# Two recurrences on one core: smaller output stores, and low parts of weights cut in other slots

**Profile.** The page is one execution under the profiler, slowest core; times in us unless marked ns, Lnnn a source line. Parts: engine busy times, 40 slices in busy tenths (PEclk is TensorE's granted clock), DMA queues, the critical chain, the costliest instruction groups (busy, mean ns, idle before and its releaser), DMA issues.

```text
span 344.8 us, 23481 instructions; the slowest of 8 cores (342.7 to 344.8 us)
## 1 busy us (share of the span) xinstructions
PE 334.3 (97%) x10140; PEld 313.7 (91%) x10140; DVE 262.0 (76%) x1295; ACT 248.1 (72%) x1172; POOL 121.2 (35%) x336
## 2 busy tenths in 40 slices
PE   7898989999999999999999999999999999999996
PEld 4557779999999999999999999999999999998884
DVE  3677889998889777777777777777777777677765
ACT  3247877777777777777777777777777777777742
POOL 2003533333443433443433443333343333344311
PEclk9999999999999999999999999999999999999999
DMA  7995000000101000000100000100000010001010
GB/s 164 341 288 191 4 2 5 8 34 5 34 4 38 4 34 6 34 6 6 35 4 34 8 34 4 37 5 34 4 35 8 4 35 6 35 4 35 4 35 32
DMA packets 5431, 14.12 MB, mean 41 GB/s; under 512 B 720, under 2 KB 976, under 8 KB 5328
## 3 DMA queue, kind: packets, MB, share of 16 engines
q1 hardware_dynamic: 5328, 12.62, 11.3%
HBM read 8.43 MB, written 4.19 MB: 37 GB/s over the span
## 4 chain that ended last, share of the span: by engine, by line
PE 89%; DVE 5%; ACT 3%; issue 1%; DMA 1%; DVEq 0%; ACTq 0%
PE acc L452 31%; PE acc L442 27%; PE acc L422 15%; PE acc L424 8%; PE acc L418 2%; PE acc L624 1%; DVE w_lo_in L880 1%; PE gate L346 1%; ACT h L713 1%; DMA small_in<-small 1%; DVE arg L940 1%; DVE z L927 1%; PE acc L346 1%; PE gate L390 1%; PE acc L366 0%
## 5 line engine op out<-in xcount | busy, mean ns | idle before, releaser
L927 DVE TENSOR_REDUCE z<-acc 128x32 f32<-128x64 f32 (+1 forms) x389 | 94.6, 244 | 65.2 <-PE acc L452 44.0
L422 PE MATMUL acc<-x_parts,w_hi_in 128*128 128x128 f16 (+1 forms) x752 | 112.0, 236 | 0.1
L442 PE MATMUL acc<-h_parts,w_in 128*128 128x16 f16 x2816 | 111.1, 169 | 0.6 <-ACT h_parts L752 0.6
L452 PE MATMUL acc<-h_parts,w_in 128*128 128x32 f16 x2816 | 108.5, 176 | 0.2
L1082 POOL TENSOR_TENSOR x_leaked<-h,leak 128x64 f32<-128x64 f32 x127 | 42.8, 337 | 173.8 <-DVE h_parts L948 173.8
L424 PE MATMUL acc<-x_parts,w_lo_in 128*128 128x64 f16 (+1 forms) x752 | 102.6, 201 | 0.0
L442 PEld LDWEIGHTS acc<-h_parts,w_in 128*128 128x128 f16 x2816 | 93.4, 96 | 4.7 <-DVE h_parts L956 1.9
L452 PEld LDWEIGHTS acc<-h_parts,w_in 128*128 128x128 f16 x2816 | 90.5, 96 | 0.6 <-DVE h_parts L948 0.3
L713 ACT ACTIVATE h<-arg 128x32 f32<-128x32 f32 x256 | 58.2, 232 | 17.9 <-DVE arg L940 1.8
L422 PEld LDWEIGHTS acc<-x_parts,w_hi_in 128*128 128x128 f16 x752 | 67.8, 97 | 2.2 <-issue 0.3
L709 ACT ACTIVATE gate<-z 128x32 f32<-128x32 f32 x256 | 51.0, 201 | 24.3 <-DVE z L927 4.6
(11 more groups left out here) (112 smaller groups left out, 315.0 us busy)
## 6 DMA issues: line engine op xcount, KB each, us to landing
out<-outs SPq DMA_DIRECT2D x15, 256.0 KB, 2.3
x_in<-x SPq DMA_DIRECT2D x5, 512.0 KB, 18.0
w_rec<-wh SPq DMA_DIRECT2D x4, 512.0 KB, 12.3
x_in<-x SPq DMA_DIRECT2D x6, 256.0 KB, 10.6
w_in<-wz SPq DMA_DIRECT2D x2, 512.0 KB, 6.5
w_in<-wx SPq DMA_DIRECT2D x2, 512.0 KB, 11.2
out<-outs SPq DMA_DIRECT2D x1, 192.0 KB, 1.8
out<-outs SPq DMA_DIRECT2D x1, 64.0 KB, 1.5
```

The source lines that it names most:

```text
L422: nc.tensor.matmul(acc, w_hi[layer][W_IN][:, k, cols], x_parts[:, :, :, k, :], start=False, stop=False, skip_group_check=True)
L442: mm = nc.tensor.matmul(acc[:, 0, at, :], w_rec(layer, step, 1)[:, k, g * P:(g + 1) * P], h_parts[layer][:, k, 0, :], start=first and step ...
L452: mm = nc.tensor.matmul(acc[:, :, at, :], w_rec(layer, step, 0)[:, k, g * P:(g + 1) * P], h_parts[layer][:, k, :, :], start=False, stop=k ...
L927: nc.vector.tensor_reduce(z[layer][:, of(ks), :], acc(chunk), AXIS.X, ALU.add).then_inc(z_made[layer], 1)
```

**Old kernel.**

- time, median of 3 runs: 347.3 us
- the profiled execution: time: 346.54 us
- its span, slowest core (all 8: 342.7 to 344.8): 344.8 us
- TensorE busy: 334.3 us (97%)
- VectorE busy: 262.0 us (76%)
- ScalarE busy: 248.1 us (72%)
- GpSimd busy: 121.2 us (35%)
- stores of eight steps: 15, 256 KB each, 2.3 us from issue to landing
- last two stores: 192 KB, 1.8 us, and 64 KB, 1.5 us

**Reference program.**

```python
# layer 0
gate  = sigmoid(h @ Wh.T + z_t @ Wz.T + b)
h_new = tanh(h * (1 - alpha) + gate * z_t)
# layer 1
next_h = tanh(x_t @ Wx + b + prev_h @ Wh)
# together
x = x + layer0(cond, x)
x = x + layer1(x, cond)
```

**Patch.**

- Outputs are stored two steps at a time (64 stores of 64 KB) and not eight.
- Low parts of layer 1's weights on VectorE. Input matrix: pieces 0, 2, 6 in slots 2, 3, 4 and a wide cut of 4 and 5 in slot 5; before, 0, 2, 4 in slots 2, 3, 4 and then 5 and 6 one by one in slot 5. Recurrent matrix: 8 and 10 in slot 6 and 12 in slot 7 as before; 14 at the very end of slot 7, and 15 in slot 8 between the gate's scan of layer 0 and the sum of layer 1; before, 14 and 15 in one wide cut in slot 7, ahead of the x piece.
- ScalarE loads the register of layer 1's unscale at the end of its extra work in slot 7, not ahead of it.
- Two zero products ahead of the product that sends the first peak of x are dropped, and the semaphore value that VectorE waits for goes from 14 to 13.

```diff
--- before.py
+++ after.py
@@ -46,6 +46,7 @@
 
 
 FIRST = 4
+STORE = 2
 FIRST_HALF_AT = 2, 3
 CHUNK_1_FROM = 3
 
@@ -55,9 +56,10 @@
 
 
 ROUNDS = (0, 1, 2, 1, 1, 1, 1, 1)
-CUTS = {2: (0,), 3: (2,), 4: (4,), 5: (5, 6), 6: (10,)}
-CUTS_BETWEEN = {6: 8, 7: 12}
-WIDE_CUTS = {7: 7}
+CUTS = {2: (0,), 3: (2,), 4: (6,), 6: (10,)}
+WIDE_CUTS = {5: 2}
+CUTS_BETWEEN = {6: 8, 7: 12, 8: 15}
+CUTS_LAST = {7: 14}
 POOL_CUTS = {2: 1, 3: 3, 4: 7, 5: 9, 6: 11, 7: 13}
 
 RESCALE = (28, 32)
@@ -300,7 +302,7 @@
             return sum(n // CUT_PIECES == which for at in places for n in at)
 
         def cuts_by_dve(which):
-            between = sum(n // CUT_PIECES == which for n in CUTS_BETWEEN.values())
+            between = sum(n // CUT_PIECES == which for n in (*CUTS_BETWEEN.values(), *CUTS_LAST.values()))
             return between + cuts_made(which, CUTS.values()) + sum(n // W_PIECES == which for n in WIDE_CUTS.values())
 
         def cuts_by_pool(which):
@@ -331,7 +333,7 @@
                     load_w(1, W_REC, wh1)
                 sp.dma_start(x_in[:, begin:end], x[:, begin:end]).then_inc(x_loaded[n], DMA_INC)
 
-            ends = [*range(0, T, 8), T - 2, T]
+            ends = range(0, T + 1, STORE)
             for begin, end in zip(ends, ends[1:]):
                 sp.wait_ge(out_made, end // PIECE)
                 if end == T:
@@ -553,7 +555,6 @@
                 pe.wait_ge(x_peak_part_made, n)
                 keep_warm(2)
             pe.wait_ge(root_made[IN0], 1)
-            keep_warm(2)
             send_first_x_peak()
             keep_warm(7)
             pe.wait_ge(scale_row_made[0], 1)
@@ -722,8 +723,6 @@
                         round_first(n)
                 if at == TAKE1:
                     load_x_scale(1, 0)
-                if at == SECOND_FROM + 2:
-                    load_unscale(1, 0)
                 for n in second_pieces(ROUNDS, at):
                     which, piece = divmod(n, W_PIECES)
                     if piece == 0:
@@ -732,6 +731,8 @@
                     round_w(1, which, piece, second_scale(which), W_PIECES)
                 if at + 1 in POOL_CUTS:
                     scale_for_pool(POOL_CUTS[at + 1])
+                if at == SECOND_FROM + 2:
+                    load_unscale(1, 0)
 
                 if at == EPOCH_TURN + 2:
                     load_x_scale(0, 1)
@@ -999,7 +1000,7 @@
             cut_first(0)
             for n in range(W_PIECES):
                 cut_w(0, W_REC, n, scales[0][0][:, C_REC:C_REC + 1], W_PIECES)
-            dve.wait_ge(warmed, 14)
+            dve.wait_ge(warmed, 13)
             for half in range(2):
                 nc.vector.memset(gate[half], 0.0).then_inc(gate_cleared, 1)
             for at, t, u, lots in slots():
@@ -1075,6 +1076,9 @@
                 cut_second(at)
                 for piece in pieces_of(at):
                     cut_piece(*piece)
+                if at in CUTS_LAST:
+                    which, n = divmod(CUTS_LAST[at], CUT_PIECES)
+                    cut_w(1, which, n, second_scale(which), CUT_PIECES)
 
         @block.gpsimd
         def _(pool):
```

**Estimate beforehand.** It took TensorE's entry into slot 9 as the bound: -0.3 (zero products) - 0.08 (slot 5) + 0.65 (slots 7 and 8), about +0.25 us, gave 347.5 us, 8 times in 10 between 346.5 and 348.2.

**Outcome.** New time over old: 1.0031, so close to no change.

The changed kernel took 347.98 us, the median of 15 runs (347.17 to 349.14). The kernel before took 346.99 us in its 15 runs of the same comparison (346.36 to 347.60). The ratio is 1.0031, with a 95% interval of 1.0020 to 1.0041: about 1.1 us slower, more than the noise. In two executions further down, one of a kernel with only the pieces moved (355.09 us) and one of the kernel before (351.91 us), the cores of a die had a mean clock down to 0.91; the ratios and the counts of cores leave them out.

A forecast was written before the change was run, and what follows sets the result against it.

The forecast's parts named there:

- likeliest case: Whole kernel: time within 0.2% of before, chance 0.63; faster by over 0.2% had 0.20, slower by over 0.2% had 0.17.
- The sign of its sum: Whole kernel: gains of 0.3 and 0.08 us against a loss of 0.65 us, about 0.25 us slower.
- What bounds the kernel: From slot 9 (about 50 us) to the last slots TensorE is full, so the moment it enters slot 9 counts.
- A scan 0.7 us earlier: Slots 7 and 8: with a narrow cut and earlier register load, the gate's scan starts near 48.1 us, not 48.79.
- layer 1's first product later: Slot 8: it waits for piece 15 behind the scan and starts at about 48.95 us, where it started at 48.12.
- 0.08 of slot 5: Slot 5: two cuts of 0.83 us become one wide one of 0.75 us, 0.08 us gained.
- TensorE's slack: Ahead of 49.70 us: only 0.28 us of slack, so TensorE enters slot 9 about 0.55 us later.
- VectorE's sums: Layer 1's first sums, behind its late first product, hold up the low state by another 0.1 us.
- Two zero products fewer, 0.3 us: Ahead of x's first peak: dropping two frees 0.5 us, but the peak is ready only at 18.94 us; 0.3 us gained.
- The clock: Slot 8: TensorE's microsecond of idleness could lower the clock and slow the kernel; similar gaps near 15 us left it at 1.00.
- The stores: Output stores: off the chain, and the last one stays 64 KB, so they change nothing.

**Why the prediction was partly right.**

It put the time at 347.5 us, within 346.5 and 348.2; 347.98 us is inside. Its likeliest case was no change that counts (0.63), with 0.17 for slower by over 0.2%; what came was slower by 0.31% (0.20% to 0.41%). The sign of its sum was right, the size too small: 0.25 us was forecast and 1.0 us measured. That the number still fits is in part luck. The forecast started from 347.3 us and the kernel before took 346.99 beside the changed one, which hides 0.3 us of the miss, and the sum had no term for the clock, which cost 0.42 us of the mean span.

The main cause of the slowdown is the low part of weight piece 15, cut in slot 8 behind the gate's scan. TensorE waits 1.21 us for it ahead of layer 1's first product, where it waited 0.17 us, and VectorE's sums then hold it up for 0.38 us more. With pieces 14 and 15 moved alone, in the kernel before, the kernel took 349.38 us beside 347.50 us, ratio 1.0055 (1.0041 to 1.0068), and both waits were there. Of the 1.21 us between the mean spans of the two traces, 0.66 is the later entry into slot 9 and 0.70 a lower clock (0.42 behind the wait, 0.28 earlier); the start gives back 0.15.

- **What bounds the kernel: right.** It said that only the entry into slot 9 counts, as TensorE is full from there on. At full clock, slot 9 to the last output took 292.26 us after and 292.28 before.
- **A scan 0.7 us earlier, but layer 1's first product later, as it waits for piece 15 behind that scan: the mechanism was right, the sum nearly.** From the scales (`set_bits`) on, that product was forecast 0.75 us later (0.83 less 0.08 of slot 5) and came 0.70 later (28.59 against 27.89 us); slot 9 was forecast 0.57 us later and came 0.66 later (30.56 against 29.90 us). Two terms were off, in opposite directions. The moved pieces alone, in the kernel before, cost 1.0 us, not 0.65: there the scan came 0.54 us earlier (28.02 us after the scales, where it was 28.56), not 0.7, and TensorE's slack gave nothing back, as it then waited 0.37 us for VectorE's sums where 0.1 was forecast. And the rest gained 0.41 us, not 0.08: with pieces 14 and 15 back in place the way from the scales to slot 9 took 29.49 us. Most of the extra came in slot 5, whose scan-to-scan time fell by 0.33 us: there the x piece behind the wide cut also ran faster, 0.38 us where it took 0.54.
- **Two zero products fewer, 0.3 us: right in kind, oversized.** The peak of x to the scales took 1.24 us on every core after; before it was 1.44 or 1.45 on six cores and 1.23 or 1.24 on two. On those two VectorE had waited 0.38 and 0.25 us for the last piece of x, so that the zero products had ended before the peak was there, and nothing was to be gained. The gain is 0.21 us on the six and 0.15 us in the mean.
- **The clock: the step that failed.** The prediction named a lower clock as a way to slower and set it aside, because a gap of the same length near 15 us had left the clock at 1.00. Here five of eight cores fell to 0.50 (1.2 GHz) around slot 9, after a wait of 1.21 us in a stretch (44 to 49 us) in which TensorE was 68 to 76% busy, and over 15 executions 90 of 120 cores had a low mean clock (0.9965 or less); before it was 39 of 320. It cost 0.42 us in the mean of the cores' stretches after slot 9, and up to 1.2 us on one core (293.48 against 292.28). As the time is that of the slowest core, most executions have one that pays. With five zero products put in the wait, everything else the same, the low clock was on 5 of 56 cores and that stretch took 292.13 us; beside the kernel with the wait unfilled (and two zero products more at the start) the mean span fell from 346.17 to 345.32 us. One early gap without a fall was no proof: the same gap of 1.21 us left core 1 at full clock too. And an early gap can bring the fall: in the kernel with only the stores changed, TensorE of core 0 waited 1.41 us for weights, and stood at 0.50 for the three microseconds behind it, where core 2 of the changed kernel waited 1.20 us at the same place and stayed at 1.00. The product behind the wait, and the first full microsecond at the lower level (columns as in the tables by stretch):

```profile
11.50 0.83 PE L358 MATMUL acc<-w_rec 128*128 128x128 bf16 x8 [1.41 <-DMA w_rec<-wh]
12.00:13.00 1.00, 1.00 (x7) 0.44 (x5) 1.00 (x2) 0.18 (x1) 0.00 (x0) 0.50 1.12 346
```

- **Another 0.28 us in the mean** came from the half clock between 31 and 36 us on two cores of the profiled execution, 1.1 us each. In the 6 us ahead of it TensorE had waited 0.58, 0.35 and 0.23 us on core 6, and just as long on core 1, which kept 1.00. It isn't the change's alone: it was on two cores of eight with only the stores changed and on one with pieces 14 and 15 back in place and stores of eight steps. So part of the 1.21 us between the two traces is luck of the execution.
- **The stores: right.** With the stores changed alone the kernel took 347.27 us beside 347.09 us, ratio 1.0006 (0.9992 to 1.0020), and the last output to the end took 2.50 us, where it was 2.48.

That the clock gate has two levels is also what the Trainium skill states in "TensorE: Matmul & The Clock Gate", Part 1: The HAM clock gate; the trace agrees, as stretches of one microsecond on core 2 read 0.50 or 1.00 and mixed values stand only where the level turns. The Trainium skill's "DMA: Bandwidth & Descriptors", Rules for kernel authors, advises to coalesce many small transfers into one large one; here 64 KB landed in 1.8 us and 256 KB in 2.3 us, so a small one moved a quarter of the data in 0.78 of the time, but nothing waited for them and the time didn't move.

Left open: without the late pieces the trace shows a way to slot 9 that is 0.41 us shorter than before, but the times gave 1.0023 (1.0006 to 1.0041) with small stores and 0.9990 (0.9974 to 1.0007) with large ones. So taking the late pieces out of the changed kernel is not shown to bring back the time of before: with small stores it took 348.05 us beside 347.50, and its mean span was equal (344.55 against 344.54 us). Its cores at full clock reached spans of 347.8 us, before 346.5. The start of the peak of x, which hangs on the first loads, varied by 3.5 us between cores and executions; that it hid the gain was argued, not shown.

**What to carry to other kernels.**

When work is moved behind a wait so that one engine finishes a step sooner, look for the engine that needs its result: winning half a microsecond for VectorE's scan was worth nothing here, as TensorE then stood for 1.2 us ahead of a full stretch. Price an idle microsecond of TensorE as more than a microsecond, as it can bring its clock to the half level for the work behind it (0.42 us in the mean of the cores here), on some cores and executions and not on others; one gap elsewhere that did no harm doesn't clear another. If the wait can't be removed, products with zeros in it can keep the clock, though not the time of the wait. And before a gain of some tenths is read from the slowest core's time, look at the mean span of all cores: here it kept the kernel with the filled wait and the one with the open wait apart, whose times overlapped.

**What was not expected of the hardware.**

The low clock came like chance on each core: with the same 1.21 us wait at the same place, core 1 kept 1.00, core 3 had about 3.5 us at the half level and core 2 nearly 7 us. Three profiled kernels have that wait unfilled, 24 cores in all: 17 had the fall around slot 9, 3 the one between 31 and 36 us, 4 neither, and none had both. So the early fall may spare a core the late one, which no run tests. Even the kernel before has cores with a low mean clock, 39 of 320.

A VectorE operation of one shape doesn't have one duration. In slot 5 of the kernel before (core 4) the x piece took 0.54 us:

```profile
40.92 0.91 DVE L880 SCALAR_TENSOR_TENSOR w_lo_in<-w_in,w_in_bits,w_hi_in 128x256 f16<-128x256 f32 x2
41.75 0.54 DVE L963 SCALAR_TENSOR_TENSOR x_parts<-x,set_bits,x_parts 128x128 f16<-128x128 f32 x1
```

and after the change (core 2) 0.38 us:

```profile
40.39 0.74 DVE L881 SCALAR_TENSOR_TENSOR w_lo_in<-w_in,w_in_bits,w_hi_in 128x512 f16<-128x512 f32 x1
41.05 0.38 DVE L964 SCALAR_TENSOR_TENSOR x_parts<-x,set_bits,x_parts 128x128 f16<-128x128 f32 x1
```

In the kernel before, GpSimd added x and the state in those microseconds (41.51 to 42.14 us, 0.63 us, where the same addition at 47.00 us took 0.45 us). Both engines were slower while they overlapped; the cause was not tested.
